# Order of score, value and output products in a grouped feature attention

**Profiler page.** How to read it: one execution, slowest core, us unless ns; L and a number is a source line. 1 busy time by engine, 2 the same in 40 slices (tenths; PEclk the granted TensorE clock), 3 DMA queues, 4 the chain that set the end, 5 groups by cost and what they waited for, 6 DMA issues and landing times.

```text
span 560.1 us, 14038 instructions
## 1 busy us (share of the span) xinstructions
PE 511.0 (91%) x5388; PEld 362.7 (65%) x5388; DVE 449.8 (80%) x913; ACT 346.1 (62%) x797; POOL 263.2 (47%) x237
## 2 busy tenths in 40 slices
PE   8799999999985799999999999769999999998982
PEld 3456666665653477777777778536777777777762
DVE  6667878977679999999998466399999999955676
ACT  4355545555442688888887754368888888875530
POOL 4587688766334442442444343044424424444455
PEclk9699999999996999999999999999999999999998
DMA  6400000000000111110111100001103201100001
GB/s 166 124 1 2 2 2 2 2 1 3 1 1 0 40 39 23 38 41 21 39 42 40 54 24 0 0 20 40 39 22 64 58 20 40 39 22 1 0 19 56
DMA packets 17226, 16.10 MB, mean 29 GB/s; under 512 B 5091, under 2 KB 12685, under 8 KB 17165
## 3 DMA queue, kind: packets, MB, share of 16 engines
q1 hardware_dynamic: 17164, 15.26, 11.4%
HBM read 5.69 MB, written 1.05 MB: 12 GB/s over the span
## 4 chain that ended last, share of the span: by engine, by line
PE 37%; issue 27%; POOLq 19%; POOL 10%; DVE 5%; ACT 1%; DMA 0%; SPq 0%; DVEq 0%
POOLq L461 15%; PE wide L1436 9%; PE wide L1525 5%; PE bank L1546 4%; PE wide L1462 4%; PE wide L1495 4%; PE bank L1436 4%; POOL xc L541 2%; POOLq L540 2%; POOLq L449 2%; POOL rstd L450 2%; PE bank L1513 2%; PE wide L1513 2%; PE bank L1536 2%; PE wide L1481 2%
## 5 line engine op out<-in xcount | busy, mean ns | idle before, releaser
L460 POOL TENSOR_TENSOR b_rn<-b_ss,power 128x16 f32<-128x16 f32 x32 | 94.2, 2942 | 159.8 <-DVE b_ss L1079 159.8
L460 POOL TENSOR_TENSOR a_rn<-a_ss,power 128x64 f32<-128x64 f32 x7 | 74.3, 10612 | 20.8 <-DVE a_ss L898 20.8
L1436 PE MATMUL wide<-b_wqkv,hT 128*128 128x512 f32 x128 | 69.5, 634 | 9.7 <-DVE b_ra L830 9.1
L732 ACT ACTIVATE b_p<-wide,b_mx 128x128 f32<-128x128 f32 x256 | 69.5, 390 | 4.1 <-DVE b_mx L1102 4.1
L628 ACT ACTIVATE a_exp<-wide,feat_bias 128x1024 f32<-128x1024 f32 x32 | 35.7, 1114 | 29.8 <-PE wide L1285 29.6
L1308 PE MATMUL wide<-a_f 64*128 64x128 f32 x768 | 52.6, 285 | 0.0
L1308 PEld LDWEIGHTS wide<-a_f 64*128 64x128 f32 x768 | 46.7, 192 | 6.7 <-issue 5.5
L1595 PE MATMUL wide<-c_hT,c_w 128*128 128x256 f32 x192 | 47.9, 385 | 2.6 <-ACT c_hT L783 1.8
L1079 DVE TENSOR_REDUCE b_ss<-b_sq 128x16 f32<-128x1024 f32 x32 | 39.0, 1218 | 11.7 <-ACT b_sq L707 11.7
L1102 DVE TENSOR_REDUCE b_mx<-wide 128x8 f32<-128x1024 f32 x32 | 39.1, 1223 | 8.5 <-PE wide L1495 6.3
L830 DVE TENSOR_TENSOR a_S<-wide,causal 128x1024 f32<-128x1024 f32 x32 | 39.1, 1222 | 8.3 <-PE wide L1308 7.9
(11 more groups left out here) (168 smaller groups left out, 1167.2 us busy)
## 6 DMA issues: line engine op xcount, KB each, us to landing
b_vb<-b_v SPq DMA_DIRECT2D x64, 130.0 KB, 2.4
b_wqkv<-L_ffn_wqkv SPq DMA_DIRECT2D x2, 768.0 KB, 5.1
result<-f_y SPq DMA_DIRECT2D x8, 128.0 KB, 1.8
c_w<-L_ffn_w SPq DMA_DIRECT2D x4, 170.5 KB
x<-L_attn_x SPq DMA_DIRECT2D x1, 512.0 KB, 5.4
b_wo<-L_ffn_wo SPq DMA_DIRECT2D x2, 256.0 KB, 5.5
x<-L_attn_x SPq DMA_DIRECT2D x2, 128.0 KB, 2.3
x<-L_attn_x SPq DMA_DIRECT2D x1, 256.0 KB, 3.1
```

What stands on the lines that cost most here:

```text
L460: G.tensor_tensor(out, x, power[:, 0:1].broadcast_to(list(out.shape)), ALU.pow)
L732: last = nc.scalar.activation(b_p[:, h], wide[2][:, h * KEYS:(h + 1) * KEYS], ACT.Exp, bias=b_mx[:, h:h + 1], scale=-1.0)
L1436: return T.matmul(out, hT[:, i // UPS % 2, at:at + P], b_wqkv[:, a * INNER:(a + 1) * INNER], start=True, stop=True)
```

**Old kernel.**

| what | value |
| --- | --- |
| median of 3 runs | 561.96 us (561.7 to 562.52) |
| profiled execution | 561.93 us, span 560.1 us |
| TensorE busy | 511.0 us, 91% |
| VectorE busy | 449.8 us, 80% |
| ScalarE busy | 346.1 us, 62% |
| GpSimd busy | 263.2 us, 47% |

**Task.**

```python
def step(carry, inp):
    kv_state, k_state = carry
    q_ch, k_ch, v_ch = inp                       # q, k: exp features, 64 per head
    kv_prod = jnp.einsum('bhtf,bhtd->bhtfd', k_ch, v_ch)
    kv_cur = jnp.cumsum(kv_prod, axis=2) + kv_state[:, :, None]
    k_cur = jnp.cumsum(k_ch, axis=2) + k_state[:, :, None]
    ctx = jnp.einsum('bhtf,bhtfd->bhtd', q_ch, kv_cur)
    den = jnp.maximum(jnp.einsum('bhtf,bhtf->bht', q_ch, k_cur), 1e-06)
    return ((kv_cur[:, :, -1], k_cur[:, :, -1]), ctx / den[..., None])
...
x = x + _layernorm(_L0_attn_ref(_layernorm(x), ...))   # ends in out @ Wout + bout
x = x + _layernorm(_L0_ffn_ref(_layernorm(x), ...))
```

**Modification.** TensorE takes the scores of step t ahead of the value products of step t-1. The output product of g-2 moves from the first step of a group to the end of the second, behind a wait until VectorE has read the qkv product from the same PSUM banks. VectorE's a_projected moves along, behind a_biased. The qkv product now waits for ScalarE's copy of the turned output (ao2_sb).

```diff
@@ VectorE, a_step
                 for j in range(4):
                     t = 4 * g + j
-                    if j == 0 and 2 <= g < BATCH + 2:
-                        a_projected(g - 2)
                     if j == 0 and FRONT <= g + 3 < BATCH:
                         x_stats(g + 3)
                     if j == turn_at(g) and g + 1 < BATCH:
                         a_normalised(g + 1)
                     if j == 1 and g + 2 < BATCH:
                         a_biased(g + 2)
+                    if j == 1 and g >= 2:
+                        a_projected(g - 2)
                     if j == 2 and g + 2 < BATCH:
                         a_squared_norms(g + 2)
@@ TensorE, a_step
                     t = 4 * g + j
                     if t + 1 < 4 * BATCH:
                         a_features(t + 1)
-                    if 0 < t <= 4 * BATCH:
+                    a_scores(t)
+                    if t:
                         a_values(t - 1)
-                    if j == 0 and 2 <= g < BATCH + 2:
-                        a_out(g - 2)
-                    if t < 4 * BATCH:
-                        a_scores(t)
                     if j == 0 and g + 2 < BATCH:
                         if g >= 2:
 
-                            pe.wait_ge(ay_sb, g - 1)
+                            pe.wait_ge(ao2_sb, g - 1)
                         a_qkv(g + 2)
+                    if j == 1 and g >= 2:
+
+                        pe.wait_ge(av_sb, min(g + 3, BATCH) * UPS)
+                        a_out(g - 2)
                     if j == turn_at(g) and g + 1 < BATCH:
                         if g + 2 < BATCH:
```

**Effect.** New time over old: 1.0205, so slower.

The changed kernel took 574.0 us (median of 6 runs, 572.47 to 574.73) against 562.24 us before (6 runs, 561.69 to 563.1): 1.0205 times, 95% interval 1.0188 to 1.0223, or 11.8 us slower. The profiled execution of the changed kernel took 572.47 us, with a span of 570.7 us. The forecast was 570.0 us, from 564.0 to 574.5.

What follows compares the result with a forecast made beforehand. The prediction took TensorE to set the pace, newly idling for VectorE's late eviction. Terms 8.0 + 2.2 - 2 + 1.2 = 9.4 us, taken as 8 for overlap, gave 570.0 us, range 564.0 to 574.5.

Steps and rivals of the forecast that it cites:

- VectorE's chain: Output product's start to a_y 0.75 us, then 3.16 us to the diagonal eviction's end: about 3.95 us with a handover.
- TensorE's cover: TensorE work between output product and next scores, 2.36 us, leaving some 1.6 us idle per group in groups 2 to 6.
- forecast of 10.2: TensorE's predicted idle time after the output product: 8.0 us in groups 2 to 6 and 2.2 us in group 7.
- The second stall: VectorE comes late into the third step: estimated 0.3 us more in four groups, 1.2 us in the sum.
- Only the last group can gain: Groups 2 to 7: TensorE busy all 15.00 us, the wait already hidden; last group busy for only 11.95 of 15.
- My strongest way to the other side: Value products' eviction waits partly real, 0.2 us in 32 steps: 6.4 us removed, kernel ends at 555.6 us; faster 0.10.
- I had forecast 2: Group 7 gives back about 2 us of its old idle time, subtracted from the predicted loss.
- my sum before the reserve: Total predicted loss, 8.0 + 2.2 - 2 + 1.2 = 9.4 us, before allowing for overlap.
- The reserve of 1.4 us: Taken off the 9.4 us because some overlap was expected to shrink the loss, leaving 8 us.
- my 8: The predicted net loss in us after shrinking the 9.4 us sum for overlap, giving 570.0 us.

**Why the prediction was right, and where its sizes were off.**

**The main cause.** The output product was put behind the scores and values of its step, while VectorE waits for it ahead of evicting those same scores, which TensorE's next scores need. The kernel with this move alone took 576.3 us against 562.3 before; with the new order of scores and values, but the output product left in its old step, it took 557.5; with the output product put ahead of the scores and values of the same step it took 559.6, against 574.0 for the change. From the output product VectorE needs 3.91 us to the end of that eviction, and TensorE has 2.04 us of work until it needs it: with 0.10 us for the handover, a stall of 1.97 us in four of the six groups that carry an output product, and more in the other two. So the whole 11.8 us loss comes from the move. The new order takes a part back, 2.3 us beside the move (576.3 to 574.0) against 4.8 us without it.

**VectorE's chain: right.** I summed 0.75 us from product to a_y and 3.16 us to the end of the eviction. The trace after has the same 0.75 and 3.16 us in group 4. The scores start 0.10 us behind it, where I had allowed 0.04 us without a row. Only in group 3 the chain took 4.20 us and not 3.91; why stays open.

**TensorE's cover: sized too large.** From that chain I subtracted 2.36 us of work, with 0.71 us for the output product, 0.59 for the turn of q and k and 1.06 for the features. The starts are 0.55, 0.53 and 0.96 us apart, 2.04 us in all. So the stall is 1.97 us and not 1.6 in groups 2 and 4 to 6, 2.27 in group 3 (with the longer chain), and 2.41 and not 2.2 in group 7: 12.56 us for a forecast of 10.2. I had taken the output product's printed duration for its slot, though a matmul's end is modelled and the next one starts earlier, and the features' slot from a place where values followed them.

**The second stall: right in kind, too small.** I estimated 0.3 us in four groups, as VectorE is late in the third step. It was 0.84, 0.52 and 1.16 us in three groups, 2.52 us for 1.2. I left out GpSimd: the root for the next input stands behind the root for the late a_y, and VectorE waited for it, 0.23 us in group 2 and 0.55 us in group 4. That is 0.8 of the 2.52 us; in group 3 it did not wait, and the rest is VectorE's lateness itself. With VectorE's reading of the output product moved behind the eviction, that wait grew to 1.92 us and this stall to 2.7 to 3.0 us, at 572.6 us. GpSimd's order was not changed by itself, so its share in the changed kernel is read from the trace alone.

**Only the last group can gain: wrong.** I called the 0.76 us for which the value products' weights wait for the eviction hidden. In most steps it is, as the products start 1.06 us after the features either way; in the fourth step of groups 2 to 4 before the change they started after 1.25 us. But the new order gains without it. An undisturbed step before, with 1.06 + 0.79 + 1.54 = 3.39 us for features, values and scores:

```profile
44.91 1.13 PE L1285 MATMUL wide<-a_qkT,omega_pad 64*128 64x512 f32 x4
45.97 0.86 PE L1338 MATMUL wide<-a_S,a_vz 128*32 128x256 f32 x16
46.75 1.61 PE L1308 MATMUL wide<-a_f 64*128 64x128 f32 x24
48.29 0.66 PE L1272 MATMUL bank<-ident,a_qkn 128*128 128x128 f32 x4
```

After, features, scores and values take 0.96 + 1.43 + 0.79 = 3.18 us. My strongest way to the other side had 0.2 us for each step, but as waits for the eviction, so its size was near by luck. TensorE's 15.00 busy us of 15 were no floor: with the new order alone groups 2 to 4 took 17.63 us each and not about 18.05, with the same products. And the group before the last had a wait of 0.85 us that could be gained too. With the new order alone the last value products of the feature attention started at 157.50 us and not 162.92, 5.4 us earlier. In the changed kernel this cannot be read by itself; stalls and clock less 9.25 us leave about 6.9 us given back, where I had forecast 2.

**The clock: missed.** Behind the longest stall, in the last group (2.24 us idle), TensorE ran at half clock. The timeline after, and the windows of the same stretch (the clock is the third number from the end):

```profile
164.29 1.73 PE L1308 MATMUL wide<-a_f 64*128 64x128 f32 x24 [2.24 <-issue]
165.95 1.51 PE L1338 MATMUL wide<-a_S,a_vz 128*32 128x256 f32 x16
167.39 1.88 PE L1349 MATMUL bank<-ident,a_oT 128*128 128x128 f32 x8
```

```profile
166.00:168.00 2.00, 2.00 (x20) 1.16 (x20) 1.90 (x4) 0.48 (x1) 1.70 (x3) 0.50 0.00 0
168.00:170.00 2.00, 2.00 (x21) 1.75 (x21) 0.63 (x4) 0.61 (x2) 1.60 (x6) 0.74 0.00 0
```

Values took 1.44 us and not 0.79, the turn back 1.81 and not 1.40 as in the last group before: 1.1 us. The errors cancel: stalls of 15.1 us for 11.4 and a clock cost of 1.1 us, against gains of about 6.9 us for 2. So the feature attention grew by 9.25 us where my sum before the reserve gave 9.4, and that nearness is luck. The reserve of 1.4 us that I took off my 9.4 us for "overlap" had no row behind it. Of the 4.0 us between my 570.0 and the measured 574.0, 1.25 us are what my 8 fell short of the measured 9.25, 1.3 us lie in unchanged code behind the feature attention, and the rest is mostly that the median lies above the profiled execution. The chain's length and the place of the stall were right, and the time lies in the range, close to its upper end.

**What to carry to other kernels.**

When two engines each run in program order, cost a moved producer by two sums from its start: what the consumer's engine must still do until the next release (here 3.9 us), and how much work the producer's engine has until it needs that release (2.0 us against 4.5 or 5.4 us in the two fast placements). Put a product that another engine is waiting for ahead of the work whose eviction stands behind that wait. Take slots from start to start, not from printed durations, and from a place where the same work follows.

**What the runs showed of the hardware that I had not expected.**

Score products that follow the features start 0.96 us after them; value products needed 1.06 us at the same place, even with the eviction long done, and so did the output product with the new order alone. Weight loads around 96.5 us after the change, and at 45.96 us before:

```profile
96.50 0.30 PEld L1285 LDWEIGHTS wide<-a_qkT,omega_pad 64*128 64x128 f32 x4 [0.17 <-issue]
97.03 0.19 PEld L1308 LDWEIGHTS wide<-a_f 64*128 64x128 f32 x2 [0.23 <-issue]
```

```profile
45.96 0.59 PEld L1338 LDWEIGHTS wide<-a_S,a_vz 128*32 128x32 f32 x16 [0.76 <-issue]
```

The first score weights are loaded at 97.03 us, 0.43 us ahead of their products; the value weights only as their products start (45.96 and 45.97). Each product of the features and scores uses 64 rows of the array, the last of the features the upper half and the first of the scores the lower; the values use all 128. The Trainium skill ("TensorE: Matmul & The Clock Gate", the section on the mechanism of packing small matmuls) says that a weight load overlaps running matmuls only where the row group differs; the two traces fit that, but no run changed the rows alone. Scores to values likewise took 1.43 us where the score weights had been loaded early, and 1.54 us where they had not.

The clock fell to half behind rather short idle times: at 166 us after 2.24 us idle in the changed kernel, and behind 2.52 to 2.85 us with VectorE's a_projected put behind the eviction. The stalls of 1.80 and 2.10 us in groups 2 to 6 of the changed kernel left it at 1.00. With the move alone, two windows of 2 us after a stall of 1.75 us in group 6 had 0.52 and 0.63, while the same stall in group 4 cost no clock, nor did 2.19 us idle in its last group. So the idle time just before does not settle it alone. The six runs of the changed kernel had mean granted clocks of 0.977 (span 570.7 us, the profiled one) and 0.968 to 0.973 (spans 571.4 to 572.9 us); such drops may be what spreads them, but only the one was seen in a trace.
